# Inverse softmax denominators spread by ScalarE and turned in one product, with loads, clears and small products placed anew

**Profiler page.** The page is one execution under the profiler, slowest core; times in us unless marked ns, Lnnn a source line. Parts: engine busy times, 40 slices in busy tenths (PEclk is TensorE's granted clock), DMA queues, the critical chain, the costliest instruction groups (busy, mean ns, idle before and its releaser), DMA issues. The chain is left out here.

```text
span 1247.6 us, 37040 instructions
## 1 busy us (share of the span) xinstructions
PE 1012.6 (81%) x13555; PEld 740.7 (59%) x13570; DVE 788.3 (63%) x2693; ACT 603.6 (48%) x1964; POOL 490.4 (39%) x479
## 2 busy tenths in 40 slices
PE   2759999999999999999998149999786767666752
PEld 2636766767666676667776038888654555444542
DVE  4567778787787877877786317776553346433644
ACT  3437776777677776777775023333252123212300
POOL 1145357374673837647333300000077777400000
PEclk9589999999999999999999569999987677767755
DMA  9831011011111111112000264444312222100000
GB/s 241 252 110 60 27 54 67 31 65 44 65 60 39 65 35 69 58 44 73 23 19 16 87 201 134 133 135 132 90 47 53 55 58 55 44 10 5 11 12 19
DMA packets 101554, 87.20 MB, mean 70 GB/s; under 512 B 14848, under 2 KB 83072, under 8 KB 101376
## 3 DMA queue, kind: packets, MB, share of 16 engines
q1 hardware_dynamic: 76704, 56.72, 14.6%
q0 software_dynamic: 8192, 16.79, 4.7%
q10 hardware_dynamic: 16480, 11.32, 3.3%
HBM read 34.45 MB, written 29.36 MB: 51 GB/s over the span
## 5 line engine op out<-in xcount | busy, mean ns | idle before, releaser
L800 ACT ACTIVATE prob<-prob,negmx 128x257 f32<-128x257 f32 (+1 forms) x512 | 242.5, 477 | 40.0 <-DVE negmx L699 37.6
L699 DVE CUSTOM_DVE_ANT_0 prob<-ps,window,nsink 128x256 f32<-128x256 f32 (+1 forms) x512 | 196.4, 441 | 0.9 <-PE ps L599 0.9
L884 POOL DMA_INDIRECT slots_x<-h,slot x128 | 126.3, 987 | 170.5 <-DVE slot L746 145.6
L403 POOL TENSOR_TENSOR swapped<-swapped,rope_sin 128x512 f32<-128x512 f32 x80 | 103.2, 1291 | 132.6 <-DMA swapped<-raw 132.1
L1381 POOL DMA_INDIRECT weu<-slots_y,slot_y x64 | 66.7, 1042 | 218.7 <-POOLq L88 199.5
L599 PE MATMUL ps<-qk 64*128 64x256 f32 (+1 forms) x1024 | 133.3, 380 | 6.8 <-PEq L88 6.4
L625 PE MATMUL ps<-ident,prob 128*128 128x128 f32 x896 | 126.4, 281 | 10.8 <-DVE carry L738 10.0
L664 PE MATMUL ps<-probT,v 128*64 128x256 f32 x896 | 125.0, 394 | 2.1 <-DVE yT L781 1.9
L625 PEld LDWEIGHTS ps<-ident,prob 128*128 128x128 f32 x896 | 95.9, 141 | 48.7 <-issue 20.5
L599 PEld LDWEIGHTS ps<-qk 64*128 64x128 f32 x1024 | 84.4, 190 | 30.6 <-issue 16.3
L1109 PE MATMUL ps<-vn,At 32*32 32x8 f32 x4096 | 50.1, 199 | 64.6 <-issue 63.7
(11 more groups left out here) (216 smaller groups left out, 1955.0 us busy)
## 6 DMA issues: line engine op xcount, KB each, us to landing
swapped<-raw SPq DMA_DIRECT2D x160, 128.0 KB, 2.1
xblk<-slots_x SPq DMA_DIRECT2D x160, 64.0 KB, 2.0
slots_y<-yblk SPq DMA_DIRECT2D x40, 256.0 KB, 2.2
weu<-in_W_up ACTq DMA_DIRECT2D x2, 2048.0 KB, 15.3
acc<-in_x SPq DMA_DIRECT2D x4, 512.0 KB, 10.4
slots_x<-zero SPq DMA_DIRECT2D x4, 512.0 KB, 6.5
xT_kept<-xT SPq DMA_DIRECT2D x4, 512.0 KB, 4.0
x_biased<-xb SPq DMA_DIRECT2D x4, 512.0 KB, 5.5
```

Source lines behind the costliest of these rows:

```text
L403: nc.gpsimd.tensor_tensor(m.swapped[:, r % RING, :], m.swapped[:, r % RING, :], m.rope_sin[:], ALU.mult).then_inc(s["sin_ready"], 1)
L699: nc.vector.tensor_tensor_reduce(out=m.prob[:, u % 4, j, 1 + w0:1 + W], in0=S[u % 2][:, j, w0:W], in1=m.window[:, w0:W], scale=-(float(DH) ...
L800: nc.scalar.activation(m.prob[:, u % 4, j, w0:W + 1], m.prob[:, u % 4, j, 1 + w0:W + 2], ACT.Exp, bias=m.negmx[:, u % 2, j:j + 1], scale=-1.0,
L884: pool.indirect_dma_start(a["slots_x"][:, :], slots, m.h2[:, sent, :], None).then_inc(m.rows_sent, 16)
```

**Starting point.**

| what | us |
|---|---|
| device time, median of 3 runs (range) | 1246.89 (1243.91 to 1247.6) |
| profiled execution, its own time | 1249.41 |
| its span | 1247.6 |
| first work of attention to its last slot | 87.93 to 692.18 |
| TensorE busy in 250 to 400 us | 144.85 of 150 |
| VectorE, ScalarE, GpSimd busy there | 117.66, 107.14, 88.05 |
| TensorE busy in the whole span | 1012.6 (81%) |

**Computes.**

```python
x = L0_attn_x
xn = _layernorm(x, axis=-1)
x = x + retention(xn, Wq, Wk, Wv, Wg, Wgt, Wo) + ffn(xn, ...)

# in ffn: 16 query heads, 4 key heads, head width 64, window 128, a sink per head
logits = jnp.einsum('bhqd,bhkd->bhqk', q, k) / math.sqrt(DH)
logits = jnp.where(mask, -jnp.inf, logits)
lse = jax.nn.logsumexp(logits, axis=-1, keepdims=True)
denom_log = jnp.logaddexp(lse, attn_sink.reshape(1, H, 1, 1))
attn = jnp.exp(logits - denom_log)
y = jnp.einsum('bhqk,bhkd->bhqd', attn, v)
x = x + (y @ proj_w + proj_b)
h2 = _rmsnorm(x, ffn_norm_w)
glogits = h2 @ gate_w + gate_b              # 32 experts, 4 chosen for each token
# every token's chosen experts: silu(g) * u @ W_down, weighted by a softmax, added to x
```

**Change tried.** In each attention unit ScalarE copies the four inverse denominators of a query row 64-fold into a new tile `spread`, and TensorE turns this tile by two 128x128 transposes ahead of the value products, instead of four products of a broadcast column with the identity behind them. The small products now always stand ahead of the values. The semaphores of a stage are cleared by GpSimd at the beginning of a later stage, and the meeting of all engines after the clears is gone. The weights are loaded on SyncE's queue instead of ScalarE's and the tables on ScalarE's; the spare blocks are cleared from GpSimd's queue between the bias additions; `W_up` comes in 8 pieces on SyncE's queue in the first 8 attention steps, `W_down` on GpSimd's queue in routing. In `gates_and_first` the gate products stand three preparation pieces apart instead of one.

```diff
 def semaphores(nc, m, names):
-    with ExitStack() as ctx:
-        s = {n: ctx.enter_context(nc.semaphore(n)) for n in names.split()}
-        yield s
-        for q in s.values():
-            nc.gpsimd.sem_clear(q)
-        nc.all_engine_barrier()
+    own = ExitStack()
+    s = {n: own.enter_context(nc.semaphore(f"{n}_of_{len(m.names)}")) for n in names.split()}
+    yield s
+    m.before_stack.close()
+    m["before_stack"], m["before_sems"] = own, list(s.values())
+
+def clear_before(nc, m):
+    for q in m.before_sems:
+        nc.gpsimd.sem_clear(q)
...
# start: SyncE
-            for name in TABLES[1:]:
-                sp.dma_start(m[name][:], a[name]).then_inc(m.tables_loaded, 16)
...
+            for src, dst in weight_loads(m, a):
+                sp.dma_start(dst, src, allow_slow_non_contiguous=True).then_inc(m.weights_loaded, 16)
...
# start: ScalarE
-            for half in range(2):
-                rows = slice(half * (E // 2), (half + 1) * (E // 2))
-                act.dma_start(m.weu[:, half, :]..., a["W_up"][...]).then_inc(m.up_loaded, 16)
...
# attention: TensorE
-                        pe.wait_ge(s["rinv_ready"], u + 1)
-                        for j in range(2):
-                            for half in range(2):
-                                n = 2 * half + j
-                                mm = pe.matmul(m.ps[DH * half:DH * half + DH, YP, (2 + j) * P:(3 + j) * P],
-                                               bc(m.rden[:, u % 2, n:n + 1], [P, DH]), m.ident[:], start=True, stop=True)
-                        mm.then_inc(s["PV_done"], 1)
+                        mm.then_inc(s["PV_done"], 1)
+
+                    def inverses(u):
+                        pe.wait_ge(s["spread_ready"], u + 1)
+                        if u >= 1:
+                            pe.wait_ge(s["yT_ready"], u)
+                        for j in range(2):
+                            pe.transpose(m.ps[:, YP, (2 + j) * P:(3 + j) * P], m.spread[:, u % 2, j, :, :].rearrange("p h r -> p (h r)"), m.ident[:])
...
                         if prep_step(st) is not None:
                             prepare(prep_step(st))
-                            small_products(st)
+                        small_products(st)
                         if 1 <= st <= U:
+                            inverses(st - 1)
                             values(st - 1)
-                        if prep_step(st) is None:
-                            small_products(st)
...
# attention: ScalarE, behind the copy of the turned probabilities and raw, ahead of the exponentials
+                    def spread(u):
+                        act.wait_ge(s["rinv_ready"], u + 1)
+                        if u >= 2:
+                            act.wait_ge(s["PV_done"], u - 1)
+                        nc.scalar.copy(m.spread[:, u % 2, :, :, :], bc(m.rden[:, u % 2, :].rearrange("p (h j) -> p j h", j=2)[:, :, :, None], [P, 2, 2, DH])).then_inc(s["spread_ready"], 1)
...
+                        if st < U:
+                            spread(st)
                         if st + 2 < U:
                             exps(st + 2, 0)
...
# attention: SyncE
+                        if st < 8:
+                            half, e0 = st % 2, st // 2 * (E // 4)
+                            sp.dma_start(m.weu[:, half, e0 * DFF:(e0 + E // 4) * DFF]..., a["W_up"][...]).then_inc(m.up_loaded, 16)
...
# first in GpSimd's program of gates_and_first, attention, routing, retention and experts
+                clear_before(nc, m)
```

More of the change, by code:

```diff
@@ L80, in semaphores @@
 @contextmanager
-def semaphores(nc, names):
-    with ExitStack() as ctx:
-        s = {n: ctx.enter_context(nc.semaphore(n)) for n in names.split()}
-        yield s
-        for q in s.values():
-            nc.gpsimd.sem_clear(q)
-        nc.all_engine_barrier()
+def semaphores(nc, m, names):
+    own = ExitStack()
[6 more added lines that the diff above has]
+        nc.gpsimd.sem_clear(q)
 def weight_loads(m, a):
@@ L138, in start @@
              "biased xn_T h_T xT_ready hT_ready z_done xT_out_0 xT_out_1 biased_out folded")
-    with semaphores(nc, names) as s, nc.Block() as block:
+    with semaphores(nc, m, names) as s, nc.Block() as block:
         @block.sync
@@ L172, in _ @@
             nc.gpsimd.memset(m.zero[:], 0.0).then_inc(s["zeroed"], 1)
+            rest = (NBLK - SPARE) // TURNS
             pool.wait_ge(m.weights_loaded, 16 * len(list(weight_loads(m, a))))
@@ L178, in _ @@
                 nc.gpsimd.tensor_tensor(m.xb[:, b % 2, :, :], m.xs[:, b % 2, :, :], bc(m.projb[:, None, :], [P, NB, D]), ALU.add).then_inc(s["biased"], 1)
+                if b == 0:
+                    pool.wait_ge(s["zeroed"], 1)
+                pool.dma_start(a["slots_x"][E * REGION + (SPARE + b * rest) * P:E * REGION + (SPARE + (b + 1) * rest) * P, :].rearrange("(r p) n -> p r n", p=P),
+                               bc(m.zero[:, None, :], [P, rest, D])).then_inc(m.slots_cleared, 16)
         @block.vector
@@ L275, in _ @@
             nc.scalar.preload_act_table_set("natural_log_exp_and_others")
-            for dst, src in ((dst, src) for src, dst in weight_loads(m, a)):
-                act.dma_start(dst, src, allow_slow_non_contiguous=True).then_inc(m.weights_loaded, 16)
+            for name in TABLES[1:]:
+                act.dma_start(m[name][:], a[name]).then_inc(m.tables_loaded, 16)
+            for name in ROUTING_TABLES:
+                act.dma_start(m[name][:], a[name].rearrange("(o n) -> o n", o=1).partition_broadcast(P)).then_inc(m.tables_loaded, 16)
             act.wait_ge(s["filled"], 2)
@@ L284, in _ @@
                 turned(b)
-            for half in range(2):
-                rows = slice(half * (E // 2), (half + 1) * (E // 2))
-                act.dma_start(m.weu[:, half, :].rearrange("p (e f) -> p e f", f=DFF), a["W_up"][:, :, half * DFF:(half + 1) * DFF].rearrange("e p f -> p e f")).then_inc(m.up_loaded, 16)
             act.wait_ge(s["hT_ready"], TURNS)
@@ L439, in bank @@
         return 4 + k % BANKS
-    with semaphores(nc, names) as s:
+    with semaphores(nc, m, names) as s:
         with nc.Block() as block:
@@ L456, in _ @@
                 nc.vector.tensor_scalar(m.gt[:], a1, 1.0 / 16.0, None, ALU.mult).then_inc(s["g_ready"], 1)
-                first(0)
+                for k in range(4):
+                    first(k)
                 dve.wait_ge(s["g_ready"], 1)
@@ L460, in _ @@
                                         bc(m.chunk[:, None, :, None], [P, NT * 4, NC, 4]), ALU.mult).then_inc(s["own_ready"], 1)
-                first(1)
-                first(2)
+                for k in range(4, 7):
+                    first(k)
                 dve.wait_ge(s["sum_done"], 1)
@@ L465, in _ @@
                                         bc(m.tile_of_8[:, None, :, None], [P, TB, P // HR, NC]), ALU.mult).then_inc(s["tot_ready"], 1)
-                for k in range(3, NP + 1):
+                for k in range(7, NP + 1):
                     first(k)
@@ L483, in _ @@
                 mm.then_inc(s["sum_done"], 1)
-                products(3)
+                for k in range(3, 6):
+                    products(k)
                 pe.wait_ge(s["own_ready"], 1)
@@ L490, in _ @@
                 mm.then_inc(s["in_done"], 1)
-                products(4)
+                for k in range(6, 9):
+                    products(k)
                 pe.wait_ge(s["tot_ready"], 1)
                 pe.matmul(m.ps[:, 3, 0:NT * NC], m.head_rows[:], m.tot_own[:].rearrange("p q t c -> p (q t c)"), start=True, stop=True).then_inc(s["tot_done"], 1)
-                for k in range(5, NP):
+                for k in range(9, NP):
                     products(k)
@@ L511, in _ @@
                 act.activation(m.e_out[:], m.ps[:, 0, :], ACT.Exp).then_inc(s["exps"], 1)
-                raw(4)
+                for k in range(4, 7):
+                    raw(k)
                 act.wait_ge(s["in_done"], 1)
                 act.activation(m.e_in[:].rearrange("p b n -> p (b n)"), m.ps[:, 2, :], ACT.Exp).then_inc(s["exps"], 1)
-                raw(5)
+                for k in range(7, 10):
+                    raw(k)
                 act.wait_ge(s["tot_done"], 1)
                 act.activation(m.decay[:], m.ps[:, 3, 0:NT * NC], ACT.Exp).then_inc(s["exps"], 1)
-                for k in range(6, NP):
+                for k in range(10, NP):
                     raw(k)
@@ L542, in attention @@
     names = (PREP_NAMES + "sinks_set S_done mx_ready exp_done "
-             "rinv_ready PT_a PT_b PTs_a PTs_b PV_done y_ready yT_ready "
+             "rinv_ready spread_ready PT_a PT_b PTs_a PTs_b PV_done y_ready yT_ready "
              "proj_done x2_ready x2_sq ms_ready r3_ready x2T_done x2Ts_ready gate_done gate_ready kept "
@@ L663, in values @@
                             for half in range(2):
-                                pe.matmul(m.ps[DH * half:DH * half + DH, YP, 0:2 * P], m.v[:, r % 2, qt - 1 + kt, (2 * (g // 2) + half) * DH:(2 * (g // 2) + half + 1) * DH],
```

(30 more changed lines are left out.)

**Estimate beforehand.** TensorE was taken to bound attention. From 1247 us, 32 us in attention and 18 us at the stage ends were subtracted, giving 1197 us, with 8 chances in 10 for 1178 to 1221.

**After the run.** New time over old: 0.9968, so close to no change.

| | before | after |
|---|---|---|
| device time, median of 17 runs each (us) | 1245.74 | 1242.39 |
| lowest and highest run | 1240.73, 1248.74 | 1238.79, 1247.11 |
| ratio after / before, 95% interval | | 0.9968 (0.9954 to 0.9981) |
| span of the profiled execution | 1247.6 | 1243.5 |
| last reciprocal of attention less the first | 585.9 | 592.4 |

What follows compares the result with a forecast made beforehand.

Steps and rivals of the forecast that it cites:

- TensorE bounds attention: In attention, 604 of the 1248 us: shortening TensorE's work shortens the kernel until another engine takes over; TensorE busy 144.85 of 150.
- 32 us: In attention: the gain counted out of TensorE's 42 us, after ScalarE's smaller margin and the small products' waiting.
- The copy was judged to fit: In each attention unit: ScalarE's new 128x256 copy takes about 0.36 us; 3.7 us of work still fit in 4.3.
- The term for TensorE's saving: In attention: two transposes at 0.28 us replace products at 0.61 us, taking 0.33 us from each of 128 units, 42 us.
- The small products were named as a loss: In attention steps without a prepared piece: they wait for ScalarE's copy; with its smaller margin, 32 of 42 us are counted.
- The stage ends: 4 us at the first stage's end, 4 us behind it, about 4 us before routing, 6 us at other ends; together 18.
- the 4 us that the sooner arrival of the first swapped rows was to bring: Behind the first stage's end: without ScalarE's issue of W_up, the first swapped rows no longer land behind that load; 4 us.
- The slow way that was named: In each attention unit: ScalarE's queue waits for the reciprocal, then copies before exponentials; 0.53 us each, 68 us, about 1255; slower: 0.06.

**Why the prediction was wrong.**

**The step that failed: that TensorE bounds attention, so that what shortens its work shortens the kernel.** It was read from 144.85 busy us in 150; the rule ahead of the prediction, that an engine busy for nearly all of a stretch limits it, fails here too. Nor did another engine take over: VectorE and ScalarE had 117 and 116 us of the 150. What set the pace was the order of work in queues that take their instructions in order. Its clearest form is a circle: the prepared product, ScalarE's bias copy, two exponentials, ScalarE's copy of the value product, VectorE's multiply, VectorE's cosine step, the next prepared product. In the changed kernel one turn of it, with the new copy, is a whole step of 4.56 us, and the load of the prepared product waited for the cosine step in 28 of 35 cases (19 of 34 in the kernel before). Behind a step with a projection TensorE waited instead for a count that came late from VectorE's queue (0.93 us in one traced step). That this order and not TensorE's work set the pace is shown by moving one instruction: with VectorE's cosine step put ahead of the multiply, and nothing else changed, the kernel before went from 1247.2 to 1226.6 us, and the changed kernel, at 1242.4 us by itself, took 1209.5 us. This is the main cause of the measured outcome: TensorE's saving turned into waiting (138.09 busy us in 150 instead of 144.85), because the pace was set elsewhere. It is not the whole cause. With the cosine step early in both kernels the new attention gains 6.1 us from the first to the last reciprocal, where it had lost 6.5 us, and not 32 us; the terms below are the rest. The Trainium skill ("Perfetto Trace Analysis", Identifying the Most-Contended Engine) warns that the busy share of matmuls is no good measure of how close a kernel is to roofline; this case agrees, for at 97% busy the kernel could still lose 1.7% with the same products.

**The copy was judged to fit, by a sum of ScalarE's work and not by a path.** Its duration was well estimated (0.36 us; 0.40 us measured, 0.29 us of it until the next instruction). But it stands inside the circle, ahead of the exponentials. Added alone to the kernel before, it cost 9.4 us, about a third of that in steps without a circle; what carries it there was not tried.

**The term for TensorE's saving was too large.** 0.33 us a unit was priced from transposes in runs of eight, at 0.14 us each. The pair of this change stands alone between other work and has 0.20 us each, so 0.21 us a unit went away, 27 us in 128 units instead of 42, even if all of it had counted.

**The small products were named as a loss and priced too low.** They and ScalarE's smaller margin had 10 us together, without a working. TensorE waits in front of them for ScalarE's copy of the turned probabilities. With them behind the values again the changed kernel took 1237.4 us, about 9 us less by the ratios; these and the copy's 9.4 us are 18 us.

**The stage ends were right in sum, partly by luck.** 18 us were forecast; with attention left as it was they gave about 14 us (8 to 21). In the trace the gaps add up to 16 us: 8.2 us up to the beginning of attention, 3.3 us behind attention, 2.1 us between experts and retention (2.7 us instead of 4.8 us), and 2.3 us at the very end (2.7 us instead of 5.0 us from the last sum to the end). But the end of the first stage brought 7.6 us where 4 were forecast (55.50 to 47.92 us), and the 4 us that the sooner arrival of the first swapped rows was to bring within the second stage came to 0.7 us: two misses that cancel.

**The slow way that was named** (ScalarE's in-order copy ahead of the exponentials) points at the right queue with the wrong weight: 9.4 us in all for the copy added alone, not 0.53 us in each of 128 units. A middle sequence paid 0.95 us over its 16 steps, 0.30 us at most in one; its last three steps paid nothing.

Put together for attention, from first to last reciprocal: the copy +9.2 us, the small products +8.0 us, the moved loads and clears +1.4 us, and +6.5 us for the whole. If the parts add up, which was not tried, the cheaper inverses gave back about 12 of their 27 us. The gains at the ends and this loss leave 16 - 6.5 = 9.5 us, of which the profiled executions show 4.1 us. Most of the difference lies in retention, where the work is the same: from its first memset to the end of its last sum it took 345.2 us in this trace (mean granted clock 0.70) and 339.6 us before (0.71), and 339.3 us (0.72) in the run that changed the stage ends alone, so it goes with the clock that was granted: over all eight profiled kernels retention took 343.1 to 345.2 us where the mean clock was 0.70, and 336.6 to 340.0 us where it was 0.71 to 0.73. Why the clock differed stays open.

**What to carry to other kernels.**

When an engine shows 97% busy, follow one instruction through a whole step before believing that this engine sets the pace: if its wait leads through other in-order queues back to itself in just the length of a step, the circle may set the pace, and cutting it shows whether it does. Look for the instruction in the circle that waits for its queue and not for its data; here moving one of VectorE's was worth 1.7% to the kernel before and, beside the change, 2.6%, without removing any work. A helper copy is priced by what stands behind it in its queue, not by the free time of its engine.

**What was not expected of the hardware.**

VectorE's product that picks the slots (128x128, two operands in SBUF) took 0.28 us in some steps of the kernel after and up to 1.08 us in others. The timeline shows it beside GpSimd's multiply:

```profile
324.54 1.26 POOL L404 TENSOR_TENSOR swapped<-swapped,rope_sin 128x512 f32<-128x512 f32 x1 [0.95 <-DMA swapped<-raw]
...
324.87 1.08 DVE L751 TENSOR_TENSOR picked<-hot,slots 128x128 f32<-128x128 f32 x1
```

It started 0.33 us into GpSimd's instruction and ended 0.15 us after it. The Trainium skill ("SBUF — State Buffer", SBUF: two separate sides) describes such a pair as an exclusive lock: one of the two blocks until the other's instruction has ended. The two ends agree with that here; no run was made for it, and what these waits cost the kernel stays open.
